# Expert stage results stored in slot order and gathered per token by the next attention

### Which function is being tuned?

```python
def _L0_ffn_ref(hidden_states, gate_w, w1, w2, w3):
    probs = jax.nn.softmax(x @ gate_w.T, axis=-1)          # T = 4096 tokens, E = 12
    rw, sel = jax.lax.top_k(probs, 2)
    rw = rw / rw.sum(axis=-1, keepdims=True)
    def per_expert(e, we1, we2, we3):                      # cap = 427 slots for each expert
        mask = sel.T == e
        fm = mask.ravel()
        pos = jnp.cumsum(fm) - 1
        slot_idx = jnp.where(fm & (pos < cap), pos, cap)
        buf = jnp.zeros(cap + 1, jnp.int32).at[slot_idx].set(ar_flat)
        flat = buf[:cap]
        valid = ar_cap < fm.sum()
        tok = flat % T
        slot = flat // T
        h = jax.nn.silu(x[tok] @ we1.T * (x[tok] @ we3.T)) @ we2.T
        return (tok, h * jnp.where(valid, rw[tok, slot], 0.0)[:, None])
    return jnp.zeros((T, H)).at[toks.ravel()].add(contribs.reshape(-1, H))

x = x + attn_a(layernorm(x))
x = x + ffn(layernorm(x))          # first expert stage
x = x + attn_b(layernorm(x))       # second attention: 2 positions, 16 heads
x = x + ffn(layernorm(x))          # second expert stage
```

### Which lines change?

Only the first expert stage and the second attention are changed. The stage now copies its results out of PSUM without a share and stores them with a plain DMA of 448 rows for each expert, in slot order, into a DRAM tensor of its own; nothing is added into the residual rows. The shares leave the one-hot planes (two planes instead of five). They are stored as float32 with a table that gives for each token and choice the row where its result lies; a result beyond the expert's capacity points at a row of zeros. The second attention loads both tables, gathers for each step of 256 tokens the four tiles of 128 result rows by indirect DMAs on GpSimd, and adds them with their shares into the residual rows by four VectorE instructions ahead of the layer norm. Its buffer of residual rows has five slots instead of six, and the gathered rows have two. The second expert stage stays as it was.

```diff
--- before.py
+++ after.py
@@ -847,14 +847,15 @@
-def moe(nc, tag, xbuf, xn_d, w, out):
+def moe(nc, tag, xbuf, xn_d, w, out, parts):
...
     HALF = E_N * NE // 2
-    PLANES = 5
+    PLANES = 5 if parts is None else 2
+    NOWHERE = E_N * SPARE
     M = PLANES * E_N
@@ -892,13 +893,18 @@
         best_no = m.sb("best_no", [P, J, 8], U32)
-        chosen = m.sb("chosen", [P, 2 * J])
+        chosen = m.sb("chosen", [P, 2, TILES])
         gap = m.sb("gap", [P, TILES])
...
         share = m.sb("share", [P, 2, TILES])
-        rest = m.sb("rest", [P, NE])
-        share_b = m.sb("share_b", [P, 3, NE], BF16)
+        if parts is None:
+            rest = m.sb("rest", [P, NE])
+            share_b = m.sb("share_b", [P, 3, NE], BF16)
+        else:
+            inside = m.sb("inside", [P, NE])
+            home_f = m.sb("home_f", [P, NE])
+            home = m.sb("home", [P, NE], U32)
         hot = m.sb("hot", [P, E_N, NE], BF16)
...
@@ -983,8 +994,11 @@
             sp.wait_ge(sets, 3)
-            for d in (xn_d, xbuf):
-                sp.dma_start(spare_of(d), zero).then_inc(cleared, 16)
+            sp.dma_start(spare_of(xn_d), zero).then_inc(cleared, 16)
+            if parts is None:
+                sp.dma_start(spare_of(xbuf), zero).then_inc(cleared, 16)
+            else:
+                sp.dma_start(parts["rows"][NOWHERE:NOWHERE + 1, :], zero[0:1, 0, :]).then_inc(cleared, 16)
             for i in range(STEPS):
@@ -993,6 +1007,19 @@
                     sp.dma_start(w2[:], w["w2T"].rearrange("e f d -> f e d")).then_inc(weights_in, 16)
+            if parts is not None:
+                sp.wait_ge(home_done, 1)
+                sp.dma_start(parts["home"], home[:]).then_inc(told_where, 16)
+                sp.dma_start(parts["share"], share[:].rearrange("p c t -> p (c t)")).then_inc(told_where, 16)
+                for e in range(E_N):
+                    sp.wait_ge(res_even, (e + 1) * ST // 2)
+                    sp.wait_ge(res_odd, (e + 1) * ST // 2)
+                    at = parts["rows"][e * SPARE:(e + 1) * SPARE, :].rearrange("(j p) d -> p j d", p=TS)
+                    sp.dma_start(at, res[:, e % 2]).then_inc(res_stored[e % 2], 16)
+                for i in range(2):
+                    sp.wait_ge(res_stored[i], E_N // 2 * 16)
+                sp.wait_ge(told_where, 2 * 16)
+                sp.wait_ge(cleared, 2 * 16)
             if out is not None:
@@ -1043,8 +1070,10 @@
                     gather(e + RB + 2)
-                scatter(e)
-            pool.wait_ge(scattered, E_N * ST * 16)
+                if parts is None:
+                    scatter(e)
+            if parts is None:
+                pool.wait_ge(scattered, E_N * ST * 16)
@@ -1092,12 +1121,17 @@
             def results(e):
-                if e >= 2:
+                if e >= 2 and parts is None:
                     act.wait_ge(scattered, (e - 1) * ST * 16)
+                elif e >= 2:
+                    act.wait_ge(res_stored[e % 2], e // 2 * 16)
                 for j in range(0, ST, 2):
                     act.wait_ge(result_full, e * ST + j + 1)
-                    nc.scalar.activation(res[:, e % 2, j, :], ps_y[0:TS, 0, :], ACT.Copy,
-                                         scale=weight[:, j, e:e + 1]).then_inc(res_even, 1)
+                    if parts is None:
+                        nc.scalar.activation(res[:, e % 2, j, :], ps_y[0:TS, 0, :], ACT.Copy,
+                                             scale=weight[:, j, e:e + 1]).then_inc(res_even, 1)
+                    else:
+                        nc.scalar.copy(res[:, e % 2, j, :], ps_y[0:TS, 0, :]).then_inc(res_even, 1)
@@ -1149,14 +1183,14 @@
                 dve.wait_ge(index_done, (i + 1) * J)
-                nc.vector.tensor_copy(chosen[:].rearrange("p (j c) -> p j c", c=2), best_no[:, :, 0:2]
+                nc.vector.tensor_copy(chosen[:, :, i * J:(i + 1) * J].rearrange("p c j -> p j c"), best_no[:, :, 0:2]
                                       ).then_inc(chosen_done, 1)
...
                         expert_no[:].unsqueeze(1).to_broadcast([P, J, E_N]),
-                        chosen[:].rearrange("p (j c) -> p c j", c=2)[:, c].unsqueeze(2).to_broadcast([P, J, E_N]),
+                        chosen[:, c, i * J:(i + 1) * J].unsqueeze(2).to_broadcast([P, J, E_N]),
                         ALU.is_equal).then_inc(hot_done, 1)
@@ -1178,20 +1212,24 @@
-            flat = share[:].rearrange("p c t -> p (c t)")
-            dve.wait_ge(e_done, 1)
-            link(nc.vector.tensor_scalar(den[:], e_gap[:], 1.0, None, ALU.add))
-            link(nc.vector.reciprocal(share[:, 0, :], den[:]))
-            link(nc.vector.tensor_tensor(share[:, 1, :], e_gap[:], share[:, 0, :], ALU.mult))
-            link(nc.vector.tensor_copy(share_b[:, 0, :], flat))
-            link(nc.vector.tensor_tensor(rest[:], flat, share_b[:, 0, :], ALU.subtract))
-            link(nc.vector.tensor_copy(share_b[:, 1, :], rest[:]))
-            link(nc.vector.tensor_tensor(share_b[:, 2, :], rest[:], share_b[:, 1, :], ALU.subtract))
+            def shares():
+                dve.wait_ge(e_done, 1)
+                link(nc.vector.tensor_scalar(den[:], e_gap[:], 1.0, None, ALU.add))
+                link(nc.vector.reciprocal(share[:, 0, :], den[:]))
+                link(nc.vector.tensor_tensor(share[:, 1, :], e_gap[:], share[:, 0, :], ALU.mult))
+
+            if parts is None:
+                flat = share[:].rearrange("p c t -> p (c t)")
+                shares()
+                link(nc.vector.tensor_copy(share_b[:, 0, :], flat))
+                link(nc.vector.tensor_tensor(rest[:], flat, share_b[:, 0, :], ALU.subtract))
+                link(nc.vector.tensor_copy(share_b[:, 1, :], rest[:]))
+                link(nc.vector.tensor_tensor(share_b[:, 2, :], rest[:], share_b[:, 1, :], ALU.subtract))
             dve.wait_ge(hot_done, 2 * STEPS)
...
             nc.vector.tensor_tensor(told[:, :, 1, :], by_n, wide(tile_no[:]), ALU.mult).then_inc(told_done, 1)
-            for q in range(3):
+            for q in range(PLANES - 2):
                 nc.vector.tensor_tensor(told[:, :, 2 + q, :], by_n, wide(share_b[:, q, :]), ALU.mult
@@ -1219,8 +1257,16 @@
             nc.vector.tensor_scalar(row_of[:], row_f[:], float(-P), None, ALU.add).then_inc(row_done, 1)
-            link(nc.vector.tensor_tensor(weight[:], facts[:, :, 2, :], facts[:, :, 3, :], ALU.add))
-            link(nc.vector.tensor_tensor(weight[:], weight[:], facts[:, :, 4, :], ALU.add))
+            if parts is None:
+                link(nc.vector.tensor_tensor(weight[:], facts[:, :, 2, :], facts[:, :, 3, :], ALU.add))
+                link(nc.vector.tensor_tensor(weight[:], weight[:], facts[:, :, 4, :], ALU.add))
+            else:
+                shares()
+                link(nc.vector.tensor_scalar(inside[:], pos[:], float(CAP), None, ALU.is_lt))
+                link(nc.vector.scalar_tensor_tensor(home_f[:], chosen[:].rearrange("p c t -> p (c t)"), float(SPARE),
+                                                    pos[:], ALU.mult, ALU.add))
+                link(nc.vector.scalar_tensor_tensor(home_f[:], home_f[:], float(-NOWHERE), inside[:], ALU.add, ALU.mult))
+                nc.vector.tensor_scalar(home[:], home_f[:], float(NOWHERE), None, ALU.add).then_inc(home_done, 1)
@@ -1235,12 +1281,17 @@
             def results(e):
-                if e >= 2:
+                if e >= 2 and parts is None:
                     dve.wait_ge(scattered, (e - 1) * ST * 16)
+                elif e >= 2:
+                    dve.wait_ge(res_stored[e % 2], e // 2 * 16)
                 for j in range(1, ST, 2):
                     dve.wait_ge(result_full, e * ST + j + 1)
-                    nc.vector.tensor_scalar(res[:, e % 2, j, :], ps_y[0:TS, 1, :], weight[:, j, e:e + 1], None,
-                                            ALU.mult).then_inc(res_odd, 1)
+                    if parts is None:
+                        nc.vector.tensor_scalar(res[:, e % 2, j, :], ps_y[0:TS, 1, :], weight[:, j, e:e + 1], None,
+                                                ALU.mult).then_inc(res_odd, 1)
+                    else:
+                        nc.vector.tensor_copy(res[:, e % 2, j, :], ps_y[0:TS, 1, :]).then_inc(res_odd, 1)
@@ -1301,7 +1352,7 @@
             pe.wait_ge(lane_told, 1)
-            pe.wait_ge(told_done, 4)
+            pe.wait_ge(told_done, PLANES - 1)
             for n in range(NE):
...
@@ -1447,6 +1505,8 @@
+            sp.dma_start(home[:], parts["home"]).then_inc(where_in, 16)
+            sp.dma_start(share[:], parts["share"]).then_inc(where_in, 16)
             load(0)
@@ -1470,13 +1530,29 @@
         def _(pool):
+            def gather(i):
+
+                if i >= GB:
+                    pool.wait_ge(added, 4 * (i - GB + 1))
+                for c in range(2):
+                    for l in range(2):
+                        n = c * TILES + l * NT + i
+                        nc.gpsimd.indirect_dma_start(
```

(49 more changed lines are left out.)

### Where does the old version spend its time?

The page is one execution under the profiler, slowest core; times in us unless marked ns, Lnnn a source line. Parts: engine busy times, 40 slices in busy tenths (PEclk is TensorE's granted clock), DMA queues, the critical chain, the costliest instruction groups (busy, mean ns, idle before and its releaser), DMA issues. The chain is left out here.

```text
span 2192.5 us, 28842 instructions
## 1 busy us (share of the span) xinstructions
PE 1798.2 (82%) x11216; PEld 938.8 (43%) x11216; DVE 1425.8 (65%) x2192; ACT 1276.0 (58%) x1110; POOL 295.8 (13%) x269
## 2 busy tenths in 40 slices
PE   4899989799888898998999946797399999457980
PEld 3444434343323333333344434442278888344430
DVE  3677987878787878878887869222465555484220
ACT  3579879698899898989988722342122222132430
POOL 0000000000000000000000010675100000114862
PEclk9899999899999999999999977787699999877885
DMA  7343425325323343443444286586511110583877
GB/s 273 130 161 107 173 75 185 111 92 188 125 92 130 109 156 112 140 159 116 140 133 123 90 282 183 140 150 97 152 39 58 58 49 30 197 261 101 148 112 195
DMA packets 163542, 294.41 MB, mean 134 GB/s; under 512 B 14416, under 2 KB 76240, under 8 KB 153808
## 3 DMA queue, kind: packets, MB, share of 16 engines
q1 hardware_dynamic: 143440, 248.52, 33.0%
q0 software_dynamic: 19968, 44.05, 11.2%
HBM read 186.10 MB, written 113.77 MB: 137 GB/s over the span
## 5 line engine op out<-in xcount | busy, mean ns | idle before, releaser
L519 ACT ACTIVATE aa_probs<-aa_ps_scores 128x2048 f32<-128x2048 f32 (+1 forms) x320 | 519.8, 1624 | 155.0 <-PE aa_ps_scores L804 148.4
L525 ACT ACTIVATE aa_probs<-aa_probs 128x2048 f32<-128x2048 f32 (+1 forms) x320 | 527.8, 1650 | 0.0
L663 DVE TENSOR_TENSOR aa_total<-aa_total,aa_probs 128x2048 f32<-128x2048 f32 (+3 forms) x256 | 487.5, 1904 | 58.4 <-ACT aa_probs L525 50.2
L800 PE MATMUL aa_ps_scores<-aa_qk 32*128 32x512 f32 (+3 forms) x2560 | 329.7, 585 | 74.8 <-ACT aa_probs L519 74.2
L822 PE MATMUL aa_ps_context<-aa_probs,aa_v 128*32 128x512 f32 (+3 forms) x2560 | 301.6, 543 | 11.3 <-DVE aa_probs L644 11.3
L800 PEld LDWEIGHTS aa_ps_scores<-aa_qk 32*128 32x128 f32 x2560 | 101.6, 186 | 236.6 <-ACT aa_probs L519 175.7
L1037 POOL DMA_INDIRECT x<-f_res,f_row_of x96 | 141.6, 1475 | 68.4 <-DMA x<-f_res,f_row_of 40.6
L1344 PE MATMUL f_ps_result<-f_w,f_hid 64*112 64x512 f32 x192 | 107.4, 684 | 30.8 <-ACT f_res L1099 30.8
L822 PEld LDWEIGHTS aa_ps_context<-aa_probs,aa_v 128*32 128x32 f32 x2560 | 50.6, 108 | 187.1 <-issue 129.5
L735 PE MATMUL aa_ps_shared<-aa_xT_hi,aa_w_hi 128*128 128x512 f32 x256 | 116.8, 456 | 8.9 <-DVE aa_xT_lo L600 7.0
L1229 DVE SCALAR_TENSOR_TENSOR f_z<-f_ps_hidden,f_up 64x448 f32<-64x448 f32 x24 | 14.8, 617 | 162.1 <-ACT f_up L1088 162.1
(11 more groups left out here) (176 smaller groups left out, 2697.5 us busy)
## 6 DMA issues: line engine op xcount, KB each, us to landing
aa_xT_hi<-turned_rows_hi SPq DMA_DIRECT2D x28, 1024.0 KB, 4.8
aa_xT_lo<-turned_rows_lo SPq DMA_DIRECT2D x28, 1024.0 KB, 7.1
aa_rows<-in_x SPq DMA_DIRECT2D x64, 256.0 KB, 3.0
f_x_in<-x SPq DMA_DIRECT2D x16, 1024.0 KB, 8.4
xn<-f_xn SPq DMA_DIRECT2D x16, 1024.0 KB, 6.9
turned_rows_hi<-aa_xT_hi SPq DMA_DIRECT2D x8, 1024.0 KB, 4.8
turned_rows_lo<-aa_xT_lo SPq DMA_DIRECT2D x8, 1024.0 KB, 7.6
values<-aa_v_out SPq DMA_DIRECT2D x32, 256.0 KB, 2.3
```

The source lines that it names most:

```text
L519: nc.scalar.activation(probs[:, u % RP, :, left:], ps_s[:, :, left:], ACT.Tanh, scale=1.0 / (SQRT_HD * CAPPED)).then_inc(tanh_done, 1)
L525: nc.scalar.activation(at, at, ACT.Exp, scale=CAPPED).then_inc(exp_done, 1)
L663: nc.vector.tensor_tensor(acc[:, :, left:], before[:, :, left:], probs[:, u % RP, :, left:], ALU.add).then_inc(summed, 1)
L800: nc.tensor.matmul(ps_s[:, h, left:], qk[rows_h, 1, keys], qk[rows_h, 0, queries], start=True, stop=False)
```

### What were the times without the change?

| | before |
|---|---|
| median of 3 runs | 2195.63 us (2193.56 to 2203.24) |
| profiled execution | 2194.33 us, span 2192.5 us |
| TensorE busy | 1798.2 us (82%) |
| VectorE busy | 1425.8 us (65%) |
| ScalarE busy | 1276.0 us (58%) |
| GpSimd busy | 295.8 us (13%) |
| indirect add into rows (L1037) | 96 issues, 1475 ns each |
| indirect gather (L1026) | 96 issues, 959 ns each |

### What happened to the run time?

New time over old: 0.9899, so faster.

| | before | changed |
|---|---|---|
| median of 5 runs | 2195.63 us | 2174.35 us (2170.37 to 2178.70) |
| ratio, 95% interval | | 0.9899 (0.9876 to 0.9923) |
| profiled execution | 2194.33 us, span 2192.5 us | 2176.26 us, span 2174.5 us |
| start to the expert stage's first GpSimd instruction | 1269.01 us | 1269.58 us |
| from there to the first gather | 108.25 us | 101.27 us |

The kernel became 21 us faster by the medians; the two profiled executions lie 18 us apart, and the lower part of the table cuts their spans at the same events. The expert stage gave 39.8 us (7.0 + 15.7 + 17.0), the attention took 19.1 us back, and the parts whose code is the same took 2.7 us.

What follows compares the result with a forecast made beforehand. With GpSimd's scatters gone, TensorE alone was to bound the expert phase. Gains of 33 us there and 5 us ahead, less 13 us at the second attention's start and 1 us in its steady part, gave 24 us: 2172 us, range 2157 to 2188.

Steps and rivals of the forecast that it cites:

- TensorE alone sets the pace, 10.5 us for each expert, 126 us: First expert stage: scatters gone, TensorE bounds; 10.5 us per expert, between 9.4 us and its lower-clock pace, 126 us.
- 33 us in the expert phase: First expert stage's expert phase: 136 us (126 plus 10 for first gather and last store) for 169 us, 33 us gained.
- 5 us for the last add to land: End of the old expert phase: some 5 us for the last add, on top of 164 us, making 169 us.
- 5 us ahead of the phase: VectorE's path before the expert phase: three planes of shares at 1.4 us each, and their splitting, leave; 5 us gained.
- 13 us lost at the attention's start: Second attention's start: tables, four gathers and four adds take 9 us; with the second step's adds 13 us lost.
- 1 us in the steady part: Second attention's later steps: VectorE's 2.8 us more per 19 us step find room, gathers run two steps ahead; 1 us lost.
- The strongest case against the gain: Second attention: in-order VectorE adds delay low parts TensorE waits for; 2.8 us lost in each of 16 steps, 2217 us.

### Why was the prediction right, and which terms were off?

The prediction was 24 us gained, 2172 us; measured were 21 us, 2174.35 us, inside the range of 2157 to 2188 us. The direction held, and so did the balance of the two parts, a large gain in the expert stage and a smaller loss in the attention. Some of its terms did not, and that the total came so close is in part luck: the loss in the attention was put too low by 6 us, and the gain in the expert phase agrees only with a granted clock that was higher after the change than before.

**The main cause.** The gain lies in the expert phase of the first expert stage, and what set it free is that GpSimd no longer carries the results away. With the changed stage alone, the attention neither gathering nor adding, the kernel ran in 0.9832 of the time before, 37 us faster (33 to 41). Two parts of that were isolated, 15 and 11 us; 7 us ahead of the phase are read from the traces alone, and some 4 us are left, within the noise:

- The adding form of the scatter. Only made to overwrite instead of add, all waits kept, the scatters of the old kernel are issued in 0.94 us instead of 1.46 us, every 1.25 us instead of every 1.77 us, and the kernel was 15 us faster (10 to 19; ratio 0.9933, 0.9912 to 0.9955). In the profiled executions that is 5.5 us up to the last result and 5.5 us behind it. The waits of each expert's stores for the landing of those before cost nothing measurable when the stores are plain: with plain stores from GpSimd the kernel took 2182.89 us with such waits and 2183.35 us without. With the adding form no run took them away; there GpSimd waited five times for about 4 us each behind its last gather, and what these waits hold of the 15 us is not known.
- The move to the sync queue. With plain indirect stores from GpSimd the last result came out 17.2 to 17.8 us before the next block began, with the sync queue's stores 6.1 us. The difference, 11 to 12 us, agrees with the whole times, 11 us (4 to 18): ratio 0.9949 (0.9928 to 0.9970) with GpSimd's plain stores, 0.9899 (0.9876 to 0.9923) with the sync queue's.

**"TensorE alone sets the pace, 10.5 us for each expert, 126 us."** Right as to who sets it: TensorE's stretch, from its first turn of gathered rows to the last result out, was 129.4 us in the changed kernel and 145.1 us before. But the gain of 15.7 us there is only half of the phase's, and it is not all the change's. At the same granted clock, 0.79 to 0.80, executions with the changed stage take 136.9 us against 145.1 us: 8.2 us, which are TensorE's two long waits for result buffers (3.73 and 4.53 us, less the usual 0.69 each) and 0.1 us less for the eviction in each expert. The other 7.5 us came with a clock of 0.85 in that execution. The pace was put too short as well: at a clock of 0.80 an expert took 11.4 us and not 10.5 us.

**"33 us in the expert phase."** The sum fitted the profiled executions (175.8 us before, 143.1 us after, from the first gather to the next block), where the prediction had 169 and 136 us: both were 7 us too low, so their difference fitted. At an equal clock it would have been 25 us (32.7 less the 7.5 us above). The prediction counted 5 us for the last add to land; measured from the last result out of PSUM, the end was 23.1 us before and 6.1 us after. GpSimd was one expert behind when TensorE had finished, and a block that ends on GpSimd's transfers took 11 us from the last issue to the next block's first instruction. The trace of the kernel before showed it: the last add was issued at 1540.91 us, and the second attention's first instruction came at 1553.09 us. Accumulating transfers have to come from GpSimd (the Trainium skill, DMA: Bandwidth & Descriptors, section "SWDGE vs HWDGE vs iDMA"), so by that page it was dropping the add that let the stores go to the sync queue; no run here tried an adding one there.

**"5 us ahead of the phase."** It was 7.0 us in the two profiled executions. The three planes at 1.44 us each are gone, and the small operations on the shares, about 2 us, now run behind the row list, when the gathers no longer wait for VectorE.

**"13 us lost at the attention's start."** It was 19.1 us, the term that was most off. The step that failed is the landing of the first gathers. The prediction let the first measurement begin 9 us later than before, for tables, gathers and adds together; it began 14.9 us later. Before, it began 3.7 us after the attention's first instruction, so the forecast was 12.7 us; measured were 18.65 us: 2.4 for the tables, 4.7 for four issues, 8.6 until the last of them had landed, 2.9 for four adds. With the other three as measured, the forecast leaves under 3 us for the landing. From the start of the fourth gather's issue to VectorE's adds passed 9.6 us, while two weight loads of 1 MB and the next rows were under way. With these loads issued only when the first step's gathers had landed, the same stretch was 4.7 us. By the Trainium skill (DMA: Bandwidth & Descriptors, section "Issuing engines are not separate DMA queues") transfers of all issuing engines run on the same 16 DMA engines and interleave; the two traces agree, 9.6 us against 4.7 us. Split by kernels that leave out the gathers, and then the adds as well: about 10 us for the gathers' issue and landing, 7 us for the adds (2.86 us in each of the first steps), of which 1.2 us is the setting of a buffer that only this comparison needs, and 2 us for the tables and the rest.

**"1 us in the steady part."** It was nothing. The steps of the attention come every 18.98 us in both kernels, with TensorE busy for all of the time at full clock, while VectorE's busy time in the same 243 us rose from 143.6 to 172.0 us and GpSimd's from 8.4 to 48.1 us. The strongest case against the gain, 2.8 us lost in each step and 2217 us in all, did not come about: VectorE had about 7.8 us of idle time in a step.

**What stays open.** The parts whose code did not change moved by 2.7 us between the two profiled executions, and TensorE's clock in the expert phase differed from execution to execution. Whether the change makes a higher clock likelier was not settled: one execution each of the old kernel and the one with overwriting scatters showed 0.79, five kernels with the changed stage 0.80 to 0.85 and one 0.93. The whole times point that way. At an equal clock the traces account for a gain of 32 us by the changed stage (7.0, 8.2 and 17.0 us), and of 13 us when the attention's 19.1 us are taken off; the ratios say 37 us (33 to 41) and 22 us (17 to 27). So some 5 to 9 us of the measured gain, an estimate, lie beyond what these stretches give at an equal clock. A higher clock is the candidate; no run tested it or shows why it would rise.

### What carries over to other kernels?

Where results are added into DRAM rows by GpSimd, price three things from the trace: the pitch of its issues against the pace of the engine that feeds it, how far it is behind when that engine ends, and the time from its last issue to the next block. Storing plainly from another queue and letting the reader gather paid here, where VectorE had idle time in every step of the reader (7.8 us of 19). What the reader lost is its start: count the first gather's landing as slow as the loads beside it make it. Keeping the adds of the first steps off the chain that prepares the weights may win some of that back; no run here tried it.

### What did the hardware show that was not expected?

**The same instructions at different clocks.** TensorE's stretch of the expert phase, 384 matmuls, is the same work in all kernels with the changed stage. It took 129.4 us at a granted clock of 0.85 in the changed kernel. Windows of two others follow, first of the one whose attention adds zeros and gathers nothing, then of the one with GpSimd's plain stores; the columns are the stretch and its length in us, the busy time of PE, PEld, DVE, ACT and POOL with their instructions, the granted clock, the DMA share and GB/s.

```profile
1381.00:1517.00 136.00, 127.68 (x383) 65.87 (x381) 29.95 (x48) 51.97 (x96) 38.80 (x42) 0.80 0.49 147
```

```profile
1380.00:1499.00 119.00, 110.59 (x384) 54.30 (x383) 30.21 (x48) 49.95 (x96) 81.60 (x85) 0.93 0.55 163
```

The stretch takes 136 us at a mean granted clock of 0.80 and 119 us at 0.93, with TensorE busy for over nine tenths of both. In the changed kernel one expert took 9.2 us at a granted clock of 1.00, which is 2.4 GHz throughout, and another 12.5 us at a mean of 0.73, part of it at 1.2 GHz. The 17 us between the two windows are nearly the whole effect of this change, so single executions of kernels like this one should be compared stretch by stretch.

**A gather's issue that VectorE held up.** Timeline of the changed kernel, GpSimd and VectorE, at the attention's start:

```profile
1536.87 2.28 DVE L1611 TENSOR_TENSOR ab_w_lo<-ab_w_raw,ab_w_hi 128x2048 fp32r<-128x2048 f32 x1
1536.95 3.04 POOL L1540 DMA_INDIRECT ab_got<-parts,ab_home  x1 [0.30 <-issue]
```

The issue took 3.04 us instead of 0.95 us. It began beside a VectorE subtraction with both operands in SBUF. The Trainium skill (SBUF — State Buffer, section "SBUF: two separate sides") states that VectorE and GpSimd take turns on a shared port pair and that the loser waits for the whole instruction; the trace agrees in kind, and the power that GpSimd computes for the second step, 0.71 us elsewhere, took 2.69 us beside the next weight split.
